# Five orders in the last block's chain, and a weight load issued in two

## The edit

- ScalarE scales the first half of the last block's x1 ahead of tile 2's Gelus, not behind them.
- VectorE works out the gate scores ahead of the ranks, and the slot numbers then release the scatter. This function also serves the three earlier blocks.
- TensorE does one quarter, not one half, of tile 3's W1 product ahead of the last block's logits.
- SyncE reads the row number of the first late tile ahead of its wait for the scatters.
- TensorE turns tile 6 between the halves of tile 5's W1 product.
- The load of Wkv's first 128 rows is issued as two, keys' and values' columns apart, and TensorE waits for each part where it is first used. The six warming matmuls ahead of it become three.

```diff
...
             sp.dma_start(b2bc, b2.rearrange("e c -> (e c)").rearrange("(a n) -> a n", a=1).to_broadcast([P, E * C])
                          ).then_inc(in_b2, 16)
             sp.wait_ge(tiles_ready, 1)
-            sp.wait_ge(scattered, 16 * NT)
             def load_tile(j, b, n):
                 r = sp.value_load(tile_row[0:1, bass.ds(j, 1)], min_val=0, max_val=E * REGION)
+                if isinstance(j, int) and j == FIRST:
+                    sp.wait_ge(scattered, 16 * NT)
                 if n is not None:
                     sp.wait_ge(out_done[b], n * 16)
                 sp.dma_start(xs[b], rows_dram[bass.ds(r, P), :]).then_inc(xs_in[b], 16)
...
         @block.scalar
         def _(act):
-            act.dma_start(wkv1, Wkv[0:P, :]).then_inc(in_wkv1, 16)
+            act.dma_start(wkv1[:, 0:INNER], Wkv[0:P, 0:INNER]).then_inc(in_wkv1, 16)
+            act.dma_start(wkv1[:, INNER:2 * INNER], Wkv[0:P, INNER:2 * INNER]).then_inc(in_wkv1v, 16)
             act.dma_start(wkv2[0:C2, :], Wkv[P:CC, 0:INNER]).then_inc(in_wkv2k, 16)
             act.dma_start(wkv2[C2:2 * C2, :], Wkv[P:CC, INNER:2 * INNER]).then_inc(in_wkv2v, 16)
             act.dma_start(scale_q[:, :], row_to_all(q_scale, D)).then_inc(in_qs, 16)
...
             gelus(1, 1)
             take_w1(3, 3)
             copy_xsT(3, 3)
+            scale_x1(NQB - 1, range(2))
             gelus(2, 2)
-            scale_x1(NQB - 1, range(2))
             keep_x2T(NQB - 1, 0)
             take_w1(4, 4)
             copy_xsT(4, 4)
...
                 if n < KT:
                     outs = (projection(n), v_projection)
                     for half, out in enumerate(outs):
+                        if n == 0:
+                            pe.wait_ge(in_wkv1v if half == 1 else in_wkv1, 16)
                         if half == 1 and n >= 1:
                             pe.wait_ge(v_kept, n)
                         pe.matmul(out, chunk1T[b], wkv1[:, half * INNER:(half + 1) * INNER], start=True, stop=False)
+                    if n == 0:
+                        pe.wait_ge(in_wkv2k, 16)
+                        pe.wait_ge(in_wkv2v, 16)
                     for half, out in enumerate(outs):
                         channels = slice(half * C2, (half + 1) * C2)
                         last = pe.matmul(out, chunk2T[b][channels, :], wkv2[channels, :], start=False,
...
                     turn(s + 1)
                 if s == 0:
-                    keep_warm(6, ident[:, :], pairbank[1][:, 0:P])
-                    for load in (in_wkv1, in_wkv2k, in_wkv2v):
-                        pe.wait_ge(load, 16)
+                    keep_warm(3, ident[:, :], pairbank[1][:, 0:P])
                 if s == KT:
                     pe.wait_ge(wq_scaled, 1)
                 if s < NU:
...
             for half in range(2):
                 turn_x2(last, half)
             turn_xs(4, 4, 0)
-            hidden(3, 3, first_half)
+            hidden(3, 3, range(1))
             logits(last)
-            hidden(3, 3, second_half)
+            hidden(3, 3, range(1, HC))
             output(2, 2, first_half)
             ranks(last)
             output(2, 2, second_half)
...
             pe.wait_ge(scattered, 16 * NT)
             keep_warm(4, both_pairs, pairbank[1][:, 0:INNER])
             turn_xs(FIRST, FIRST, 0)
-            hidden(FIRST, FIRST)
+            hidden(FIRST, FIRST, first_half)
             turn_xs(FIRST + 1, 0, 1)
+            hidden(FIRST, FIRST, second_half)
             with pe.Fori(0, LATE // XB - 1) as i:
                 for b in range(FIRST, FIRST + XB):
                     ffn_step(i * XB + b, b % XB, i + (b + 2) // XB)
...
             def place(blk):
+                dve.wait_ge(logit_exp, blk + 1)
+                route_link(dve.tensor_reduce(score[:, :], lexp, AX.X, ALU.add), blk)
+                route_link(dve.reciprocal(score[:, :], score[:, :]), blk)
+                dve.tensor_scalar(of_tiles(gate, blk * TQ, TQ), score[:, :], tanh_ffn[:, 0:1], None, ALU.mult)
                 dve.wait_ge(ranks_done, blk + 1)
                 route_link(dve.tensor_copy(count, bank[3][:, 0:TE].rearrange("p (e t) -> p e t", e=E)), blk)
                 flat = "p e t -> p (e t)"
...
                                              ALU.add), blk)
                 route_link(dve.tensor_tensor(slot_e, slot_e, onehot, ALU.mult), blk)
                 route_link(dve.tensor_reduce(slot_f[:, :], slot_e.rearrange("p e t -> p t e"), AX.X, ALU.add), blk)
-
-                dve.wait_ge(logit_exp, blk + 1)
-                dve.tensor_copy(of_tiles(slot_i, blk * TQ, TQ), slot_f[:, :])
-                route_link(dve.tensor_reduce(score[:, :], lexp, AX.X, ALU.add), blk)
-                route_link(dve.reciprocal(score[:, :], score[:, :]), blk)
-                dve.tensor_scalar(of_tiles(gate, blk * TQ, TQ), score[:, :], tanh_ffn[:, 0:1], None, ALU.mult
-                                  ).then_inc(routed, 1)
+                dve.tensor_copy(of_tiles(slot_i, blk * TQ, TQ), slot_f[:, :]).then_inc(routed, 1)
             def behind(blk, k):
...
```

More of the change, by code:

```diff
@@ L248, in flamingo_block @@
         in_ctx = [sem(f"in_ctx{i}") for i in range(len(CTX_PARTS) - 1)]
-        in_ctx_tail, in_wkv1, in_wkv2k, in_wkv2v, in_nullk, in_nullv = (
-            sem(n) for n in ("in_ctx_tail", "in_wkv1", "in_wkv2k", "in_wkv2v", "in_nullk", "in_nullv"))
+        in_ctx_tail, in_wkv1, in_wkv1v, in_wkv2k, in_wkv2v, in_nullk, in_nullv = (
+            sem(n) for n in ("in_ctx_tail", "in_wkv1", "in_wkv1v", "in_wkv2k", "in_wkv2v", "in_nullk", "in_nullv"))
         in_wq, in_gnorm, in_qs, in_ks, in_mask1, in_mask2 = (
```

## What the kernel has to compute

```python
# x: 2048 x 256, ctx_768: 1601 x 192; 8 heads of 64; 8 experts, 256 -> 512 -> 256
x = x + tanh(g_xattn) * xattn(layernorm(x), ctx_768, ...)
x = x + tanh(g_ffn) * ffn(layernorm(x), ...)

# xattn
q = stable_layernorm(x, g_norm) @ Wq
k, v = split(context @ Wkv)            # a null key and value are put in front
q, k = l2norm(q) * q_scale, l2norm(k) * k_scale
out = softmax(q @ k.T * 8.0) @ v
return stable_layernorm(out @ Wo, g_out)

# ffn
logits = (x @ w_red) @ normalised(wg).T
gates = softmax(logits); score = max(gates); e = argmax(gates)
h = gelu(x @ W1[e] + b1[e])
return (h @ W2[e] + b2[e]) * score
```

## Where the time went without the edit

| | |
|---|---|
| median of 3 runs | 615.68 us (615.48 to 616.94) |
| the profiled execution | 615.84 us, span 614.1 us |
| TensorE (PE) busy | 587.1 us, 96% |
| VectorE (DVE) busy | 457.3 us, 74% |
| ScalarE (ACT) busy | 361.0 us, 59% |
| GpSimd (POOL) busy | 155.9 us, 25% |
| mean granted TensorE clock | 0.997 |
| chain that ended last, by engine | PE 68%, DVE 14%, POOL 6%, issue 5%, ACT 3%, DMA 2% |

### One profiled run, no edit

One profiled execution on the slowest core, in us unless ns is written; L12 is line 12 of the kernel. 1 busy time (PEld: TensorE's weight loads), 2 busy tenths in 40 slices (PEclk: granted clock), 3 DMA queues, 4 the chain that ended last, 5 costly groups with the idle time before them and its releaser, 6 DMA issues.

```text
span 614.1 us, 10417 instructions
## 1 busy us (share of the span) xinstructions
PE 587.1 (96%) x3372; PEld 274.6 (45%) x3373; DVE 457.3 (74%) x712; ACT 361.0 (59%) x483; POOL 155.9 (25%) x189
## 2 busy tenths in 40 slices
PE   5899998999999999999999999999999999999995
PEld 3344553333333532342352234244324358679995
DVE  2797996878888769878967996986888876723332
ACT  1345666767666476766637775655676537346651
POOL 1756884000000034103007200201610202512222
PEclk9999999999999999999999999999999999999998
DMA  8800999999400000002300000400000190242320
GB/s 257 300 2 1 360 376 376 376 375 377 167 1 18 0 19 19 1 17 88 136 17 0 17 17 0 155 0 0 0 0 0 51 305 4 102 133 84 103 82 17
DMA packets 37785, 66.82 MB, mean 109 GB/s; under 512 B 3093, under 2 KB 11510, under 8 KB 37624
## 3 DMA queue, kind: packets, MB, share of 16 engines
q1 hardware_dynamic: 32990, 57.76, 27.3%
q0 software_dynamic: 2384, 6.31, 2.8%
q10 hardware_dynamic: 2378, 2.34, 1.4%
HBM read 20.89 MB, written 43.28 MB: 104 GB/s over the span
## 4 chain that ended last, share of the span: by engine, by line
PE 68%; DVE 14%; POOL 6%; issue 5%; ACT 3%; DMA 2%; DVEq 0%; ACTq 0%; POOLq 0%; SPq 0%
PE bank L841 23%; PE pairbank L827 17%; PE bank L1031 7%; PE pairbank L1041 5%; PE bank L859 4%; DVE region L1259 3%; DVE region L1254 3%; POOL region L524 3%; PE pairbank L785 2%; PE pairbank L786 2%; POOL rows L527 2%; ACT region L606 2%; PE bank L798 1%; DMA region<-in_L_xattn_Wkv 1%; PE bank L852 1%
## 5 line engine op out<-in xcount | busy, mean ns | idle before, releaser
L606 ACT ACTIVATE region<-pairbank,key_bias,sim_scale 128x1024 f32<-128x1024 f32 (+1 forms) x208 | 241.7, 1202 | 139.4 <-PE pairbank L827 123.4
L1254 DVE TENSOR_TENSOR region<-region 128x1024 f32<-128x1024 f32 (+1 forms) x174 | 217.4, 1250 | 34.0 <-ACT region L606 28.1
L841 PE MATMUL bank<-region,v 128*64 128x512 f32 (+1 forms) x832 | 201.9, 605 | 1.5 <-ACT region L606 1.4
L827 PE MATMUL pairbank<-q_now,kT 64*128 64x512 f16 (+1 forms) x1248 | 154.8, 378 | 4.8 <-ACT region L606 4.5
L827 PEld LDWEIGHTS pairbank<-q_now,kT 64*128 64x128 f16 (+1 forms) x1248 | 51.9, 95 | 126.6 <-ACT region L606 60.4
L841 PEld LDWEIGHTS bank<-region,v 128*64 128x64 f32 (+1 forms) x832 | 50.3, 136 | 105.0 <-issue 99.6
L520 POOL TENSOR_TENSOR st_w<-st_w,minus_half 128x4 f32<-128x4 f32 x4 | 4.1, 1034 | 205.5 <-DVE st_w L1294 205.5
L1259 DVE RECIPROCAL region<-bank 128x512 f32<-128x512 f32 x15 | 50.3, 3350 | 0.0
L501 POOL TENSOR_TENSOR inv_norm<-norm_sq,minus_half 128x8 f32<-128x8 f32 x29 | 48.6, 1676 | 2.5 <-POOL norm_sq L498 0.2
L689 ACT ACTIVATE region<-bank,b1t 128x128 f32<-128x128 f32 x92 | 26.3, 370 | 35.6 <-PE bank L1031 35.6
L1031 PE MATMUL bank<-region 128*128 128x128 f32 x368 | 45.3, 276 | 1.5 <-issue 0.9
(11 more groups left out here) (235 smaller groups left out, 621.8 us busy)
## 6 DMA issues: line engine op xcount, KB each, us to landing
tokens_by_expert<-empty_rows SPq DMA_DIRECT2D x8, 4369.0 KB, 33.7
region<-tokens_by_expert SPq DMA_DIRECT2D x18, 257.0 KB, 2.7
q_now<-q_later SPq DMA_DIRECT2D x12, 256.0 KB, 2.2
rows<-in_x SPq DMA_DIRECT2D x4, 512.0 KB, 10.5
w_first<-in_L_ffn_W SPq DMA_DIRECT2D x1, 2048.0 KB, 15.1
q_later<-in_L_ffn_W SPq DMA_DIRECT2D x1, 2048.0 KB, 7.7
kT<-in_L_ffn_W SPq DMA_DIRECT2D x2, 1024.0 KB, 7.1
region<-tokens_by_expert ACTq DMA_DIRECT2D x5, 257.0 KB, 3.2
```

The source lines that it names most:

```text
L606: act.activation(probs[k % NP][0:r, :], pairbank[k % 2][0:r, :], ACT.Exp, bias=key_bias[0:r, kt:kt + 1], scale=sim_scale[0:r, :]).then_inc ...
L827: last = pe.matmul(pairbank[k % 2][0:r, i * QB:(i + 1) * QB], kT[channels, pair, of_key, kt * P:kt * P + r], q_now[channels, 2 * pair + of ...
L841: last = pe.matmul(bank[pair % 2][i * D:(i + 1) * D, :], v[0:r, kt, h * D:(h + 1) * D], probs[k % NP][0:r, i * QB:(i + 1) * QB], start=(kt ...
L1254: dve.tensor_tensor(acc[0:r, :], acc[0:r, :], probs[k % NP][0:r, :], ALU.add).then_inc(psum_added, 1)
```

## Expected

The prediction took the kernel to be bound by TensorE in the attention. From 615.68 us it took off 2.0 us for the last block and late tiles and added 0.1 us for the start: 613.8 us, between 612.6 and 615.0.

## Measured

Run time stayed within half a per cent, down by 0.37%.

The changed kernel takes 613.66 us in the median of 20 runs, the kernel before 616.16 us in 20 runs beside them. The ratio is 0.9963, with a 95% interval of 0.9953 to 0.9973: faster by 0.37%, about 2.3 us by the ratio and 2.5 us by the medians. The two profiled spans differ by 2.7 us (614.1 and 611.4).

What follows compares the result with a forecast made beforehand.

Steps and rivals of the forecast that it cites:

- x1's scaling: Last block: scaled ahead of tile 2's Gelus, x1 lets TensorE's transposes start about 0.65 us earlier.
- The quarter product: Last block: four matmuls moved behind the logits put about 0.5 us before the ranks, giving back some 0.35 us.
- The ranks: Last block: they come 0.3 us earlier, after the gain from x1's scaling and the loss from the quarter product.
- The scores ahead of the ranks: VectorE, last block: scores fill its idle gap before the ranks, so the scatter is released 0.57 us earlier.
- The row number read ahead of the wait for the scatters: First late tile's load: the read and its tail, 0.8 us, fit before the scatters' end; about 0.55 us counts.
- Tile 6's turn inside tile 5's product: Late expert tiles: the turn inside the hidden product removes TensorE's idle 0.60 us, which reaches the end.
- The start: TensorE can work 1.5 us earlier, but another issue of 0.45 us delays scale and mask loads: 0.1 us lost.
- The forecast way to a slower kernel: Start: half the warm-up, first two projections at half clock, 6 us more less 2, ending at 619.7; slower 0.05.

Runs made afterwards that it cites:

- the start alone: The kernel before with only Wkv's load in two, the waits where each part is first used, and three warming matmuls; 615.95 us against 616.62, ratio 0.9989.

## Looking back

### Why the prediction was right, and where it was not

The forecast was 613.8 us by a gain of 1.9 us; measured were 613.66 us and a gain of 2.5 us by the medians. The direction and the range held. That the time is met within 0.2 us is in part luck: the forecast started from a median of 615.68 us where 20 runs gave 616.16, and its terms were off to both sides.

The main cause of the measured gain is that TensorE no longer waits in two places of the last block's chain. With ScalarE's scaling of x1 alone put back behind tile 2's Gelus the end came 0.87 us later, and with the turn of tile 6 alone put back behind the whole W1 product of tile 5 it came 0.90 us later; together that is most of the 2.19 us that the stretch behind VectorE's factors for the last block's second norm gave.

- **x1's scaling, forecast at 0.65 us:** the mechanism held, the term was too small; undone it cost 0.85 us at the start of tile 5's product. The forecast counted TensorE's idle 0.64 us. Left out was that the first matmuls of a running engine overlap with those before them: in the chain, which counts from the end of the work before, the four transposes took 0.66 us behind the wait and take 0.44 us now, 0.22 us more won.
- **The quarter product, forecast to give back 0.35 us:** right in mechanism and size. With half of tile 3's W1 product ahead of the logits again, not a quarter, the ranks came 0.38 us earlier and the end 0.37 us. TensorE had to do the moved matmuls in any case, and between logits and ranks it was the engine that ended last. So the changed kernel would be faster without this one of its orders.
- **The ranks, forecast 0.3 us earlier by these two steps:** they came 0.48 us earlier (7.89 us behind the factors, 8.37 before), since the first step gave more.
- **The scores ahead of the ranks, forecast at 0.57 us:** near in size, but by another path. From the first read of the ranks to the release of the scatter 2.46 us became 1.89 us, the forecast 0.57. Yet in the changed kernel the chain does not run over the scatter: it runs from the slot numbers to the next output that VectorE finishes, and from there over TensorE's outputs and warming matmuls. From the read of the ranks to that output it took 2.99 us in both traces with the old order and 2.48 or 2.49 us in all six with the new one (the changed kernel and five variants of it), so 0.50 us reaches TensorE. This order was not undone alone; subtracting the four terms that were leaves about 0.45 us of the 2.14 us won by the end of tile 6's product (2.14 - 0.85 - 0.36 - 0.86 + 0.38).
- **The row number read ahead of the wait for the scatters, forecast to count 0.55 us of 0.8 us:** this step failed; the term was too large. Put back it moved the load of the first late tile by 0.92 us but the product behind it by only 0.36 us, and that with a load that took 3.27 us to land; with the 2.97 us of the kernel before, by estimate, nothing would have been lost. The forecast had the warming matmuls end at the tile's landing, as they did in the kernel before (538.58 and 538.61 us). In the changed kernel they end at 22.06 us behind the factors, while the load, issued at 17.97 us, has landed by about 21.4: no load of a late tile took longer than 3.4 us there. With two of the four warming matmuls behind the scatters left out, TensorE stood still for 1.25 us and the product started 0.25 us earlier. So the matmuls hide most of the read.
- **Tile 6's turn inside tile 5's product, forecast at 0.60 us:** the mechanism held, the term was too small; undone it cost 0.86 us at the end of tile 6's product. Again only the idle time had been counted.
- **The start, Wkv's load issued in two, forecast as a loss of 0.1 us:** this step failed too. It said that one more issue of 0.45 us on ScalarE's queue delays the scale and mask loads behind it. The issue of the mask's load began at 5.89 to 6.35 us in the seven traces with the split (the changed kernel, five variants of it and the start alone), 6.01 in the mean, against 5.88, so little of the 0.45 us came through: the query scale's issue, 1.12 us before, took 0.61 to 0.68 us in all seven. The landing scatters by 1 us (the mask's cast begins at 12.38 to 13.36 us, 12.89 before) and shows no delay. VectorE did wait for the mask, as forecast, but the forecast put at nothing the wait of 0.29 us for ScalarE's squares that stood behind it: the first sum of squares began 0.75 us behind the mask's cast, where it was 1.13 us before. With the start alone changed this was so too; its time, 0.9989 of the kernel before (0.9975 to 1.0002), doesn't resolve it. By the traces the start is worth about 0.4 us, and 0.5 us in the profiled run, where the mask also landed 0.1 us earlier.

The forecast way to a slower kernel, the first two projections at half the clock for want of warming, came true in part and cost nothing. Only four matmuls of the first projection were slow, 2.82 us where they took 1.95 us before; they began 2.4 us earlier, and ScalarE's squares behind them ended 0.4 to 1.2 us before VectorE read them in all seven traces with three warming matmuls.

### What to carry to other kernels

Where one engine must turn from filler work to the chain, what counts is which engine ends last between two points of the chain: moving its own work across a point that it also ends gains nothing, and moving another engine's work out of its way gained here the idle time (0.64 and 0.60 us) and about 0.2 us for the restart besides. Warming matmuls ahead of a load's landing are sized for one landing time; when a change makes the load earlier they can become the wait, as here, so look at both whenever either moves. In a chain that several loads feed, compare how far a step lies behind the last load, not its time from the start, since the landings scattered by 1 us from run to run here.

### What the runs showed of the hardware

TensorE's first matmuls ran at half the speed while the clock column showed the full one. The projection of tile 0 by Wkv's first rows, from the timeline of the kernel before:

```profile
9.84 1.95 PE L770 MATMUL pairbank<-region 128*128 128x512 f32 x4 [0.40 <-DMA region<-in_L_xattn_Wkv]
```

The same four matmuls, the next step and tile 1's from the timeline of the changed kernel:

```profile
7.47 2.82 PE L774 MATMUL pairbank<-region 128*128 128x512 f32 x4
...
10.22 1.13 PE L780 MATMUL pairbank<-region 64*128 64x512 f32 x4
...
12.33 1.99 PE L774 MATMUL pairbank<-region 128*128 128x512 f32 x4 [0.61 <-DVE region L1179]
```

And TensorE's busy time in two stretches of the changed kernel (stretch; length, busy, count; granted clock, DMA share, GB/s):

```profile
7.00:8.50 1.50, 1.50 (x6) 1.00 1.07 231
8.50:10.00 1.50, 1.50 (x4) 1.00 0.99 269
```

After 5.3 us of idleness, four transposes and three warming matmuls, the four take 2.82 us, about 0.85 us for each later one by the times of its weight loads (8.33 and 9.18 us). They took 1.95 us, 0.43 us each, in the kernel before, after six warming matmuls, and tile 1's take 1.99 us again. In the seven traces with three warming matmuls the four took 2.53 to 3.31 us. The ratio of 0.85 to 0.43 us is that of the engine's two levels, 1.2 and 2.4 GHz, yet the column says 1.00: so early in a run the durations must be read, not the clock. The Trainium skill ("Advanced Engine Details and Errata", Clock Domains) has the array's clock gated to 1.2 GHz when idle; the durations here agree with it. The slow matmuls cost nothing here: they began 2.4 us earlier (7.47 against 9.84 us), and ScalarE's squares, which follow them, ended at 12.48 us, while VectorE's sum, which reads the squares, began at 13.53 us behind the mask.

Work that restarts from idleness adds more to the chain than the same work behind a running engine: four transposes 0.66 us against 0.44, two 0.44 against 0.22. The rows themselves differ less (0.66 and 0.60, 0.44 and 0.38), because behind a running engine they begin before the work ahead of them has ended.

An issue of a load on ScalarE's queue has no fixed price: the query scale's, with the same shape, took 1.12 us in the kernel before, as the fourth of the queue, and 0.61 to 0.68 us as the fifth in all seven traces with the split.
